# Expert gates broadcast from DRAM instead of by a matmul, the output matrix folded into the attention values, and the down products of the first half as one fp32 matmul

**Profiler page.** One profiled execution on the slowest core, in us unless ns is written; L12 is line 12 of the kernel. 1 busy time (PEld: TensorE's weight loads), 2 busy tenths in 40 slices (PEclk: granted clock), 3 DMA queues, 4 the chain that ended last, 5 costly groups with the idle time before them and its releaser, 6 DMA issues.

```text
span 137.4 us, 2089 instructions
## 1 busy us (share of the span) xinstructions
PE 117.6 (86%) x616; PEld 81.3 (59%) x616; DVE 108.7 (79%) x333; ACT 82.4 (60%) x188; POOL 18.6 (14%) x43
## 2 busy tenths in 40 slices
PE   5917955696879799799896999999998999999990
PEld 5904534353646497378673676667766667767760
DVE  5877699887979959698496699998994799769852
ACT  5214698749893255337546756764575687587720
POOL 4050000700012493000330000004040000000000
PEclk9995599959999999999999999999999999999998
DMA  4699000000000000000000000000000000000004
GB/s 87 203 366 389 12 2 0 0 2 0 5 0 0 0 0 5 2 0 0 0 5 0 0 0 0 0 2 0 0 0 7 0 0 0 0 0 0 2 5 153
DMA packets 2171, 4.28 MB, mean 31 GB/s; under 512 B 240, under 2 KB 1648, under 8 KB 1904
## 3 DMA queue, kind: packets, MB, share of 16 engines
q1 hardware_dynamic: 2160, 4.15, 8.7%
HBM read 3.63 MB, written 0.52 MB: 30 GB/s over the span
## 4 chain that ended last, share of the span: by engine, by line
PE 65%; DVE 18%; ACT 6%; issue 6%; POOL 1%; POOLq 1%; DVEq 0%; ACTq 0%
PE bank L717 10%; PE bank L719 9%; PE bank L718 9%; PE bank L818 9%; PE bank L873 5%; PE bank L746 4%; PE bank L750 3%; PE bank L828 3%; PE bank L773 3%; PE bank L801 2%; DVE keys L542 2%; PE bank L803 2%; PE bank L807 1%; PE bank L805 1%; DVE shift_l L365 1%
## 5 line engine op out<-in xcount | busy, mean ns | idle before, releaser
L542 DVE TENSOR_TENSOR keys<-bank,values 128x512 f32<-128x512 f32 x32 | 21.9, 689 | 7.6 <-ACT values L686 6.4
L686 ACT ACTIVATE values<-bank 128x512 f32<-128x512 f32 x32 | 19.1, 596 | 12.8 <-PE bank L719 12.8
L550 DVE TENSOR_TENSOR hid_lo<-keys,hid_hi 128x512 fp32r<-128x512 f32 x32 | 21.2, 683 | 0.8 <-ACT hid_hi L693 0.4
L693 ACT ACTIVATE hid_hi<-keys 128x512 fp32r<-128x512 f32 x32 | 19.6, 628 | 2.5 <-PE bank L719 1.6
L717 PE MATMUL bank<-hid_hi,v_lo 128*128 128x512 f32 x32 | 16.2, 506 | 0.0
L818 PE MATMUL bank<-prob,proj 128*65 128x256 f32 x64 | 15.1, 382 | 0.2 <-ACT prob L647 0.2
L717 PE MATMUL bank<-xm_hi,k_lo 128*128 128x512 f32 x32 | 14.6, 455 | 0.6 <-ACT gateT L677 0.6
L647 ACT ACTIVATE prob<-bank 128x512 f32<-128x512 f32 x16 | 8.9, 594 | 9.4 <-PE bank L807 7.8
L873 PE MATMUL bank<-gateT,expand 96*128 96x512 bf16 x32 | 12.5, 391 | 0.9 <-DVE keys L542 0.8
L719 PE MATMUL bank<-hid_hi,v_hi 128*128 128x512 f32 x32 | 12.7, 396 | 0.0
L718 PE MATMUL bank<-xm_lo,k_hi 128*128 128x512 f32 x32 | 12.6, 395 | 0.0
(11 more groups left out here) (134 smaller groups left out, 248.7 us busy)
## 6 DMA issues: line engine op xcount, KB each, us to landing
keys<-keys_in SPq DMA_DIRECT2D x1, 1024.0 KB, 7.8
values<-values_in SPq DMA_DIRECT2D x1, 1024.0 KB, 9.8
out<-x_mid SPq DMA_DIRECT2D x4, 128.0 KB, 1.9
wa<-wa_in SPq DMA_DIRECT2D x1, 320.0 KB, 3.6
vecs_x<-x_in SPq DMA_DIRECT2D x1, 256.0 KB, 5.5
cx<-ctx_in SPq DMA_DIRECT2D x2, 96.0 KB, 2.8
cx<-ctx_in SPq DMA_DIRECT2D x1, 192.0 KB, 5.9
wb<-wb_in SPq DMA_DIRECT2D x1, 145.0 KB, 5.8
```

The source lines that it names most:

```text
L542: dve.tensor_tensor(hid[:, n % 3, :], gates_bank(n)[:, :], relu[:, n % 2, :], ALU.mult).then_inc(hid_ready, 1)
L550: dve.tensor_tensor(hid_lo[:, n % RING, :], hid[:, n % 3, :], hid_hi[:, n % RING, :].bitcast(F32), ALU.subtract).then_inc(hid_lo_ready, 1)
L686: act.activation(relu[:, n % 2, :], bank[H_BANK[n % 2]][:, :], ACT.Relu).then_inc(relu_ready, 1)
L693: act.activation(hid_hi[:, n % RING, :], hid[:, n % 3, :], ACT.Copy).then_inc(hid_hi_ready, 1)
```

**Old kernel.**

| what | value |
|---|---|
| median of three executions | 139.21 us |
| the profiled execution, its own time | 139.16 us |
| its span in the trace | 137.4 us |
| PE / PEld busy | 117.6 / 81.3 us |
| DVE / ACT / POOL busy | 108.7 / 82.4 / 18.6 us |
| moved by DMA | 4.28 MB, 8.7% of the 16 DMA engines' time for the program's queue |
| chain that ended last | PE 65%, DVE 18%, ACT 6%, issue 6% |

**Reference program.**

```python
# cross attention; keys and values come from the context and from the latents themselves
xn = layernorm(ctx, ln_x_g, ln_x_b)
ln = layernorm(layernorm0(x), ln_l_g, ln_l_b)
q = ln @ Wq.T
kv = concatenate([xn @ Wkv.T, ln @ Wlkv.T], axis=1)      # 512 keys for each batch
k, v = kv[..., :128], kv[..., 128:]
qn = rmsnorm(q, qn_g) * 64 ** -0.5
kn = rmsnorm(k, kn_g)
attn = softmax(where(full_mask, einsum('bhid,bhjd->bhij', qn, kn), -max))
out = einsum('bhij,bhjd->bhid', attn, v).reshape(b, m, 128)
x = x + tanh(g_xattn) * (out @ Wo.T + bo)
# mixture of experts
xt = layernorm0(x).reshape(-1, 128)
gates = sigmoid(einsum('nd,ed->ne', xt, expert_sel))
gate_full = gates of the top 4 of 32, else 0
scores = relu(einsum('nd,edf->nef', xt, keys)) * gate_full[:, :, None]
x = x + tanh(g_ffn) * einsum('nef,efv->nv', scores, values)
```

**Modification.**

- Gates: the transposed gates (32 experts x tokens, fp32) go from ScalarE's `gateT` to a DRAM tensor, and for each chunk one DMA of 256 KB lays the two experts' rows over 128 partitions, with the 64 copies as the outermost dimension of its source. The two experts of a chunk now alternate over the partitions (keys and values are laid out so by the host). There are six slots. The bf16 matmul, `expand` and the three bf16 parts of the gates are gone, and VectorE takes relu and gate in one instruction.
- Values: `fold` multiplies Wo (scaled by the tanh) into the value matrices; `vlat` and `vctx` then make values of 128 columns for each head, and `attend` gives the projected output directly. `out_proj`, the copy of the attention output and the copies of the projections to SBUF are gone; `project` makes queries and keys alone.
- Down: the 16 chunks of the first half use one fp32 matmul with the unsplit values and hidden units; the second half keeps the three fp32r matmuls and the split.
- Output: it is stored transposed (128 x 1024), `finish` on VectorE reads the accumulator directly, and `turn_res` transposes x_mid ahead of time.
- Single 128-column matmuls (`warm`) stand between TensorE's stages of the first batches; some constants move from VectorE to GpSimd and ScalarE; up-products have three banks, and the lists of stages are new.

The core of the diff:

```diff
-WARM_UP = 12
-DOWN = 3
-RING = DOWN + 1
+WARM_UP = 1
+RING = 4
+WHOLE = 16
 NT = B * S // P
 BT = S // P
 KT = 2 * BT
...
-G = 6
+SLOTS = 6
...
-        relu = values[:, 0:2 * HN].rearrange("p (i n) -> p i n", i=2)
+        gateT = sb("gateT", [E, B, S])
+        gate_rows = nc.dram_tensor("gate_rows", (E, B * S), F32, kind="Internal").ap()
+
+        gated = inT[:, :, :, :].rearrange("p i b s -> p (i b s)").rearrange("p (i n) -> p i n", i=SLOTS)
         hid = keys[:, 0:3 * HN].rearrange("p (i n) -> p i n", i=3)
         hid_hi, hid_lo = sb("hid_hi", [P, RING, HN], F32R), sb("hid_lo", [P, RING, HN], F32R)
...
+            for h in range(HALF):
+                for b in range(HB * h, HB * h + HB):
+                    sp.wait_ge(gateT_ready, b + 1)
+                    sp.dma_start(gate_rows[:, S * b:S * b + S], gateT[:, b, :]).then_inc(rows_out[h], 16)
+                sp.wait_ge(rows_out[h], 16 * HB)
+                for c in range(EC):
+                    n = EC * h + c
+                    if n == 0:
+                        sp.wait_ge(proj_done, 2 * B)
+                        sp.wait_ge(vlat_done, B)
+                        sp.wait_ge(vctx_done, B)
+                    if n >= SLOTS:
+                        sp.wait_ge(hid_ready, n - SLOTS + 1)
+                    sp.dma_start(gated[:, n % SLOTS, :],
+                                 gate_rows[2 * c:2 * c + 2, HN * h:HN * (h + 1)].unsqueeze(0).to_broadcast([F, 2, HN])).then_inc(gated_in[n % SLOTS], 16)
...
+            pool.memset(shift_c[:, :, :, :], 0.0).then_inc(zeros_ready, 1)
+            pool.wait_ge(zeros_ready, 1)
+            pool.memset(shift_c[:, :, :, 32:SH:64], 1.0).then_inc(shift_ready, 1)
             for b in range(B):
-                pool.memset(proj[:, b, :, G - HEADS:G, DH:DH + 1], 1.0).then_inc(ones_ready, 1)
-            pool.memset(ident_b[:, :], 0.0).then_inc(ident_zero, 1)
-            pool.wait_ge(ident_zero, 2)
-            pool.affine_select(out=ident_b[:, :], in_=ident_b[:, :], compare_op=ALU.not_equal, fill=1.0, base=0,
-                               pattern=[[-1, P]], channel_multiplier=1).then_inc(ident_b_ready, 1)
+                pool.memset(vw[:, b, :, :, D:D + 1], 1.0).then_inc(ones_ready, 1)
+            pool.memset(eps[:, :], LN_EPS).then_inc(eps_ready, 1)
...
-            def constants():
-
...
             def up(h, c):
                 n = EC * h + c
 
-                dve.wait_ge(relu_ready, n + 1)
-                dve.wait_ge(spread_done, n + 1)
-                if n >= 3:
-                    dve.wait_ge(hid_hi_ready, n - 2)
-                    dve.wait_ge(hid_lo_ready, n - 2)
-                dve.tensor_tensor(hid[:, n % 3, :], gates_bank(n)[:, :], relu[:, n % 2, :], ALU.mult).then_inc(hid_ready, 1)
+                dve.wait_ge(up_done, n + 1)
+                dve.wait_ge(gated_in[n % SLOTS], 16 * (n // SLOTS + 1))
+                free_hid(n - 3)
+                dve.scalar_tensor_tensor(hid[:, n % 3, :], bank[H_BANK[n % len(H_BANK)]][:, :], 0.0, gated[:, n % SLOTS, :],
+                                         ALU.max, ALU.mult).then_inc(hid_ready, 1)
+
+            def free_hid(n):
+                if 0 <= n < WHOLE:
+                    dve.wait_ge(down_done, n + 1)
+                elif n >= WHOLE:
+                    dve.wait_ge(hid_hi_ready, n - WHOLE + 1)
+                    dve.wait_ge(hid_lo_ready, n - WHOLE + 1)
 
             def split(h, c):
                 n = EC * h + c
+                m = n - WHOLE
                 dve.wait_ge(hid_ready, n + 1)
-                dve.wait_ge(hid_hi_ready, n + 1)
-                if n >= RING:
+                dve.wait_ge(hid_hi_ready, m + 1)
+                if m >= RING:
                     dve.wait_ge(down_done, n - RING + 1)
-                dve.tensor_tensor(hid_lo[:, n % RING, :], hid[:, n % 3, :], hid_hi[:, n % RING, :].bitcast(F32),
+                dve.tensor_tensor(hid_lo[:, m % RING, :], hid[:, n % 3, :], hid_hi[:, m % RING, :].bitcast(F32),
                                   ALU.subtract).then_inc(hid_lo_ready, 1)
 
             def finish(h):
                 for b in range(HB * h, HB * h + HB):
-                    t = slice(BT * b, BT * b + BT)
-                    dve.wait_ge(resT_done, HB if h == 0 else b + 1)
-                    dve.scalar_tensor_tensor(res[:, t, :].rearrange("p t d -> p (t d)"), turned(b),
-                                             tanh_g[:, 1:2], x_mid[:, t, :].rearrange("p t d -> p (t d)"),
-                                             ALU.mult, ALU.add).then_inc(res_ready, 1)
+                    dve.wait_ge(midT_ready, b + 1)
+                    dve.wait_ge(down_done, EC * (h + 1))
+                    dve.scalar_tensor_tensor(res[:, b, :], bank[ACC_BANK[h]][:, S * (b % HB):S * (b % HB) + S],
+                                             tanh_g[:, 1:2], x_midT[:, b, :], ALU.mult, ALU.add).then_inc(res_ready, 1)
...
             def project(b):
...
+                act.wait_ge(proj_done, 2 * b + 1)
+                act.activation(sq[:, b, 0:KT * HEADS, :].rearrange("p r d -> p (r d)"), bank_of(b, PROJECT)[:, :],
+                               ACT.Square).then_inc(squares_ready, 1)
+                act.wait_ge(proj_done, 2 * b + 2)
+                act.activation(sq[:, b, KT * HEADS:NR, :].rearrange("p r d -> p (r d)"), bank_of(b, PROJECT + 1)[:, 0:S],
+                               ACT.Square).then_inc(squares_ready, 1)
+
...
-            def attend(b, a):
...
+            def turn_res(b):
+                act.wait_ge(midT_done, b + 1)
+                act.wait_ge(xmT_done, b + 1)
+                act.activation(x_midT[:, b, :], res_bank(b)[:, 0:S], ACT.Copy).then_inc(midT_ready, 1)
...
+            def warm(i):
+
+                if i == 0:
+                    pe.wait_ge(ident_ready, 1)
+                for _ in range(WARM_UP):
+                    pe.matmul(bank[5][:, 0:P], ident[:, :], ident[:, :], start=True, stop=True)
+
...
+                pe.wait_ge(inT_ready, 2 * b + 1)
+                if b >= HB:
+                    pe.wait_ge(vlat_ready, b + 1)
+                for t in range(BT):
+                    last = pe.matmul(bank_of(b, PROJECT)[:, 4 * DH * t:4 * DH * (t + 1)], xnT[:, b, P * t:P * t + P],
+                                     wa[:, A_LAT:A_CTX], start=True, stop=True)
+                last.then_inc(proj_done, 1)
+                pe.wait_ge(inT_ready, 2 * b + 2)
+                if b >= HB:
+                    pe.wait_ge(vctx_ready, b + 1)
+                for t in range(BT):
+                    last = pe.matmul(bank_of(b, PROJECT + 1)[:, P * t:P * t + P], cnT[0:DC, b, P * t:P * t + P],
+                                     wa[0:DC, A_CTX:A_SEL], start=True, stop=True)
+                last.then_inc(proj_done, 1)
+
+            def fold(i):
+                pe.wait_ge(wo_ready, 1)
+                for a in range(HEADS):
+                    wo = wb[:, B_WO + D * a:B_WO + D * a + D]
+                    pe.matmul(bank[7][:, D * a:D * a + D], wb[:, B_LV + D * a:B_LV + D * a + D], wo, start=True, stop=True)
+                    last = pe.matmul(bank[7][0:DC + 1, D * (HEADS + a):D * (HEADS + a) + D],
+                                     wb[:, B_CV + (DC + 1) * a:B_CV + (DC + 1) * (a + 1)], wo, start=True, stop=True)
+                last.then_inc(fold_done, 1)
+
+            def vlat(b):
+                pe.wait_ge(fold_ready, 2)
+                pe.wait_ge(inT_ready, 2 * b + 1)
+                if b == 1:
+                    pe.wait_ge(vlat_ready, 1)
+                if b == 3:
+                    pe.wait_ge(vctx_ready, HB)
+                bk = value_bank(b, 0)
+                for t in range(BT):
+                    lat = xnT[:, b, P * t:P * t + P]
+                    for a in range(HEADS):
+                        o = bk[:, D * (HEADS * t + a):D * (HEADS * t + a) + D]
+                        last = pe.matmul(o, lat, folded[:, D * a:D * a + D], start=True, stop=(a > 0))
+                        if a == 0:
+                            pe.matmul(o, wb[:, B_ONE:B_ONE + P], wb[:, B_WO:B_WO + D], start=False, stop=True)
+                last.then_inc(vlat_done, 1)
+
+            def vctx(b):
+                if b == 0:
+                    pe.wait_ge(row_ready, 1)
+                if b == 1:
+                    pe.wait_ge(vctx_ready, 1)
+                pe.wait_ge(fold_ready, 2)
+                pe.wait_ge(inT_ready, 2 * b + 2)
+                bk = value_bank(b, 1)
+                for t in range(BT):
+                    last = pe.matmul(bk[:, HEADS * D * t:HEADS * D * (t + 1)], cnT[:, b, P * t:P * t + P],
+                                     folded[0:DC + 1, HEADS * D:], start=True, stop=True)
+                last.then_inc(vctx_done, 1)
 
...
+            def attend(b, t):
+
+                if b == 0:
                     pe.wait_ge(ones_ready, B)
-                pe.wait_ge(prob_ready, 2 * HEADS * b + HEADS + a + 1)
-                for t in range(KT):
```

(147 more changed lines are left out.)

312 lines of the change are left out of this document (135 added, 177 removed).

**Forecast.** The prediction took TensorE to bound the kernel from about 72 us to the end, with the chain changing between engines before. Its terms summed to -11.7 us, so about 127.5 us, range 121.5 to 132.5.

**Outcome.** Run time went down by 8.9%.

The changed kernel takes 0.911 of the time before (95% interval 0.906 to 0.917): 126.9 us against 139.2 us, so it is faster by 12.3 us.

What follows compares the result with a forecast made beforehand.

Steps and rivals of the forecast that it cites:

- sum of -11.7 us: Whole kernel: -3.7 + 1.8 - 2 - 5 - 1.5 - 1.3 us, giving about 127.5 us.
- TensorE bounds the end of the kernel: From about 72 us to the end, TensorE bounds the kernel; before that the chain changes between engines.
- steps of 0.23 us: Expert stage: an fp32r matmul of 512 columns starts 0.23 us after the previous one; a chunk before costs seven, 1.61 us.
- the spread (-3.7): Second half of the expert chunks: only the bf16 matmul spreading the gates is dropped, 16 x 0.23 = -3.7 us.
- the transposes of x_mid (+1.8): Second half of the expert stage: these transposes add about 1.8 us, estimated from the same transposes at the end.
- the waits (-2): Fewer waits for VectorE and ScalarE, which lose relu and half of the splits: perhaps -2 us.
- the fp32 product (forecast 0.90 us): First half of the chunks: 0.90 us on TensorE against 0.69 us for the three parts replaced, so the half gains nothing.
- shorter projections and a clock held up give 5 us: Attention: batch 0's 4.6 us and batch 1's 2.7 us of projections fall to about 1.5 us each, -5 us.
- moved constants 1.5 us: Start of the kernel: constants leave VectorE ahead of the first statistics, which start at 5.8 us, -1.5 us.
- wider values cost nothing: Attention: wider values cost what the output projection and smaller projections save, about 0.
- The end gets 1.3 us shorter: Last matmul to last VectorE result: transposes and the copy vanish, 2.5 us become about 1.2, -1.3 us.
- The strongest counter-case: Expert stage: gate transfers at 110 GB/s take 75 us instead of 49, total about 150 us; chance of slower 0.04.

**Why the prediction was right, and where its steps missed.**

The forecast was 127.5 us, within 121.5 to 132.5, from a sum of -11.7 us; the kernel took 126.9 us, -12.3 us. The main cause is the expert stage: TensorE bounds it, and the 32 bf16 matmuls that spread the gates are gone from it. With one such matmul a chunk put back, the changed kernel took 133.6 us, +6.7 us, and TensorE was busy for all of 34.0 us between 76 and 110 us. The transfers that replace them cost nothing that the trace of the changed kernel shows: no wait of VectorE's gate instruction ended with one. The sum is closer than its parts: attention gave less than forecast and the expert stage more, so that the total agrees to 0.6 us is in part luck.

Step by step, with the span cut at equal work (see the table of parts in the section on the result: start to the transposes of batch 2's normalised rows, from there to the last down matmul, and the end):

1. *TensorE bounds the end of the kernel, and the time is counted in its steps of 0.23 us.* Right: an extra matmul in each chunk cost 0.21 us of it. But the stretch from the transposes of batch 2 to the last down matmul went from 56.7 to 50.3 us, -6.4 us, where the terms for the spread (-3.7), the transposes of x_mid (+1.8) and the waits (-2) made -3.9 us. The next two steps say which terms were off.

2. *In the first half the fp32 product (forecast 0.90 us) eats what the spread frees, so the half gains nothing.* The size was nearly right: 0.86 us, against 0.70 us for three fp32r matmuls and 0.23 us for the spread, which leaves a gain of 0.07 us a chunk, 1.1 us in 16. Where VectorE is not short of time the fp32 product costs what TensorE pays: used in the second half too, the kernel took 129.3 us, +2.4 us for 16 x 0.16 us. The Trainium skill, "FP8 and Floating Point Precision", section "TensorE Precision Notes", counts four passes for true fp32; the trace is near that, since the 0.86 us are 3.7 times the 0.23 us of an fp32r matmul of the same size. What the step left out is VectorE: the product was weighed on TensorE alone. With three fp32r products in the first half the changed kernel took 131.1 us, 4.2 us more, although TensorE had 2.6 us less to do. VectorE was then busy for 21.7 of 24 us with the low parts of 0.68 us each beside the layer norm and the choice of experts of batches 2 and 3, and TensorE waited (18.9 of 24 us busy). The dear product is what lets the half run at TensorE's speed.

3. *Lighter VectorE and ScalarE give fewer waits, -2 us, and the transposes of x_mid cost +1.8 us.* Both terms were mis-sized. Before the change TensorE had 0.7 us of idle time between 76 and 132.5 us, so there were no 2 us of waiting to win. The relief works another way: it keeps away waits that the change would have brought. Without the spread a chunk of split products takes TensorE 1.40 us, and VectorE needs 0.69 + 0.68 = 1.37 us for it, with the attention of batches 2 and 3 on top. The transposes of x_mid are eight records of 0.11 us, 0.9 us in all, six of them ahead of the last down matmul. And the output projection of batch 3, eight records and 0.9 us, stood in this stretch too and is gone; the forecast had set it off against wider values in attention. The spread of the 30 chunks in this stretch, the fp32 products and these terms make about 5 us of the 6.4; the rest was not taken apart.

4. *In attention, shorter projections and a clock held up give 5 us, moved constants 1.5 us, and wider values cost nothing.* This missed: the part up to the transposes of batch 2 became 4.7 us shorter in a profile of the same lists at the full clock, and 2.8 us shorter in the changed kernel's own, where 6.5 us were forecast. The working had two slips: the 2.7 us taken for batch 1 belong to batch 2 (the projection of batch 1 took 1.56 us in its place), and the two falls named there, from 4.6 and 2.7 to 1.5 us, make 4.3 us and not 5. The projections themselves fell further than forecast (batch 0 from 4.6 to 1.3 us, batch 2 from 4.1 to 1.4 us), and the first transposes came at 7.5 us, not 9.9, but not all of that reached the end of the part. The fillers alone, put into the kernel before, gave 1.9 us, with the mean granted clock at 0.995 or more; taken out of the changed kernel they changed the time by 0.2 us, within the noise, at a clock of 0.973 to 0.986. Both figures are net of the time that fillers take, which is seen at one place: with them the first row maxima of the changed kernel start at 22.2 us, without them at 20.65 us. What the clock alone is worth stays open, and so do the shares of fewer columns, the earlier start and the copies that are gone, and the cost of the wider values and of `attend`: they were not run apart.

5. *The end gets 1.3 us shorter.* From the last down matmul to VectorE's last result it was 2.53 us and is 1.56 us, so -1.0 us. The whole end, to the last instruction, went from 5.15 to 3.68 us, -1.5 us; the other 0.5 us come after VectorE's last result.

6. *The strongest counter-case, gate transfers at 110 GB/s because 64 copies read the same rows.* It did not come, and the 110 GB/s rest on no run (by its own figures, 75 us in place of 49 on top of 127.5, it would also be 153.5 us and not about 150): between 76 and 104 us the transfers moved 180 GB/s with a DMA share of 0.55, and two slices of the page reach 295 and 302 GB/s. The Trainium skill, "DMA: Bandwidth & Descriptors", section "Rules for kernel authors", says that an outermost dimension smaller than 16 leaves part of the 16 engines unused; 64 is above that, and the trace agrees in that the mean busy share of all 16 reached 0.9 in two of the slices in which the gates move. Another order of the dimensions was not tried.

**What to carry to other kernels.**

Where one engine bounds a stage, a small operation on it is paid in full: 0.21 us, 32 times. Price a dearer instruction on all engines at once, and for the kernel as it will be: the same exchange, one fp32 matmul for three fp32r ones with their splits, won 4.2 us where VectorE had other work and lost 2.4 us where it had none, although before the change TensorE hardly waited for VectorE at all. Matmuls that only hold the clock take time themselves: they gained 1.9 us net in a kernel with some 10 us at the half clock, and nothing measurable in the other. And when a stage is compared before and after, cut both timelines where the lists have done the same work.

**What was unexpected of the hardware.**

The granted clock fell in a stretch before which TensorE had hardly been idle. In the changed kernel's profile it was 0.50 (1.2 GHz) between 55 and 58 us, after 40 us (10 to 50) in which TensorE was busy for 9.0 to 10.0 of every 10 us; just ahead of the fall, from 52 to 54 us, it was busy for 1.1 of 2 us, and its longest pause was 0.8 us. In two other executions of the same kernel the mean clock was 0.999 and 1.000, and they took 126.5 and 127.2 us instead of 128.7. The fillers, the last of which ends at 26.4 us, do not prevent this; in the kernel before with fillers added, the profiled execution had 0.83 over the window from 20 to 30 us, after 10 us with TensorE busy for 9.1. And the first 14 filler matmuls of the changed kernel, from 1.52 us on, took 5.99 us for 28 records, 0.21 us each, while the next ten records of fillers took 0.11 us each, though the clock row of the profile is at its full level in both: the row does not show the slow start.
